# Cross-attention and feed-forward: the feed-forward weights are split during attention, kept in DRAM and loaded ready

## The chip, the cores and the metric

One core of a Trainium2 chip runs the whole kernel. The metric is the device time of one execution in microseconds (µs); of several executions the median is taken. The core's engines are named as the profile names them: PE (TensorE, matmuls; PEld is its weight load), DVE (VectorE), ACT (ScalarE), POOL (GpSimd), SP (SyncE, which here issues every DMA). Each engine runs its own list of instructions in order, and semaphores tie the lists together.

## The reference

Sixteen sequences of 512 tokens with 512 features go through a cross-attention on 77 context rows each, and then through a feed-forward network whose weights are int32 codes with a scale for each group of 128 rows.

```python
x = x + xattn(layernorm(x), ctx, ctx, mask, ...)        # 16 heads of 32, softmax over 77 keys
x = x + ffn(layernorm(x), ...)
# ffn(x):
h  = layernorm(x) * ln_gamma + ln_beta                  # [8192, 512]
w1 = (fc1_q - 128) * fc1_scales                         # [512, 2048], scale per group of 128 rows
y  = silu(h @ w1 + fc1_bias)
w2 = (fc2_q - 128) * fc2_scales                         # [2048, 512]
return x + 0.5 * (y @ w2 + fc2_bias)
```

## The kernel before, in words

Every fp32 operand of a matmul is split in two parts, `hi` (rounded to the format fp32r that PE takes) and `lo` (the rest), and a product is made in passes: hi by hi, lo by hi, hi by lo.

**Stage 1** (`keys_and_values`) makes the keys and values of all sequences and keeps them in DRAM.

**Stage 2** (`attention`) runs over the sequences b = 0 to 15, in bodies of four steps g = 0 to 3. The order of the work is written out by hand for each engine; bodies 0, 1, 14 and 15 are straight code and the others a loop over pairs. In a step PE transposes the probabilities (`transpose_p`, L916, three groups T0, T1, T2 through two banks), makes the scores (L907), the queries of the next sequence (L894), the output projection of the last (L942) and the weighted values (L930). ACT takes each hi part out of PSUM (`t_his` L650, `a_his` L670) and does the exponentials (L660). DVE subtracts for the lo parts (L743, L749), adds the mask, finds peaks and totals; it turns the mask into a bias once per sequence (`make_bias`, L724, at the end of step 0), takes the statistics of sequence b + 2 (L149) and finishes them (`layernorm`, L156 to L161, at the end of step 1). POOL multiplies the probabilities by the inverse totals (`norm`, L598) and adds the output bias (`add_bo`, L592). SP walks a list of loads and stores with waits between them: at the head of body b it loads a part of `res` and the `x` of sequence b + 2 (L141), and at its end it stores the finished rows (L549).

**Stage 3** (`feed_forward`) runs over the sequences again, each in 16 steps f = 0 to 15 over the hidden features. The codes are used as they are, since small integers are exact in fp32r: `fc1` multiplies h by the codes of `w[f]` into four banks `g_bank[k]`, one per scale group (L1589, L1592). ACT begins y with group 0 (`begin`, L1396), DVE adds groups 1 to 3 with their scales (`add_group`, L1490), ACT applies silu twice (L1404, L1405), POOL subtracts for the lo part of a (L1333). Two steps later PE does the second product, 128 columns of it with scaled weights (L1604) and 384 with codes (`fc2_codes`, L1620, L1623), which DVE or ACT and POOL scale and sum (L1505, L1413, L1345). The layernorm of the next sequence is made in between: statistics on DVE (`layernorms`, at the end of step 7), the rest on POOL (`finish_ln`, in step 8), h on ACT (L1147), transposes by PE (L1565) in steps 11 to 14, scaled by ACT (L1381) and split (L1389, L1325).

**The weights** are made in stage 3, under sequence 0. SP loads the int32 codes and the scales of slice f; DVE subtracts 128 (`dequantise`, L1104, L1106), ACT rounds (`split_hi`, L1152, L1154), POOL subtracts for the lo part of the codes (`code_lo`, L1137), DVE for that of the scaled columns (`split_lo`, L1111), and DVE takes the largest lo part of the codes (`peak_of_lo`, L1118). The first `UNDER` = 2 slices are made at the end of stage 2, the rest two steps ahead of use. In sequence 0 PE multiplies by the lo parts of the codes too (L1591, L1622). At its end the peaks are reduced over the partitions (L1365, on POOL); if all are zero, PE leaves these passes out of all later sequences:

```python
            start()
            body(0, 0, True)
            pe.wait_ge(lo_known, 1)
            used = pe.value_load(lo_used[0:1, 0:1], min_val=0, max_val=1)
            with pe.If(used != 0):
                others(True)
            with pe.Else():
                others(False)
```

Of the kernel before, what the change touches and what calls it, by code (L numbers as in the profile page):

```python
# [24 lines left out]
P = 128  # L25
# [19 lines left out]
NS = 3  # L45
DW = DM - NS * P
CODES = DM + NS * P
CODE_HI, CODE_LO = slice(0, CODES), slice(CODES, 2 * CODES)
W2_HI, W2_LO = slice(2 * CODES, 2 * CODES + DW), slice(2 * CODES + DW, 2 * CODES + 2 * DW)
# [18 lines left out]
AHEAD = 2  # L68
UNDER = AHEAD
LOADS = 4  # L70
# [380 lines left out]
def attention(nc, head, ff_head, x, mask, k_dram, v_dram, x2_dram, w_q, w_o, k_diag, v_diag):  # L451


    with ExitStack() as ctx:
# [18 lines left out]
        bias = sb("bias", [P, 2, TT, KEYS])  # L473
        score = ctx.enter_context(nc.psum_tensor("score", [P, TT, 512], F32))
# [11 lines left out]
        exp_done, totalled, inverted, normed = (sem(n) for n in ("exp_done", "totalled", "inverted", "normed"))  # L486
        block = ctx.enter_context(nc.Block())
# [18 lines left out]
        def _(sp):  # L506
            def load_x(b):
                if exists(b):
                    sp.wait_ge(t_full, ordinal("A3", b - 1) + 1)
                    head.load_x(sp, b)  # L510

# [40 lines left out]
            def start():  # L552
# [5 lines left out]
                load_v(0, 0)  # L558

            def body(b, par):  # L560
# [9 lines left out]
                if isinstance(b, int) and b == LAST:  # L570
                    sp.wait_ge(score_full, BATCH * KT)
                    ff_head.on_sync(sp)
                for t in range(3):
                    store_x2(b - 1, t)

            def end():
# [5 lines left out]
                for t in range(TT):  # L582
                    sp.wait_ge(x2_out[t], 16 * BATCH)

# [3 lines left out]
        def _(pool):  # L588
# [11 lines left out]

            def start():
                head.finish_ln(pool, 1)
# [23 lines left out]
        def _(act):  # L626
# [37 lines left out]

            def a_his(b, par, g):
# [7 lines left out]
            def start():  # L673
                for k in range(KT):
                    x_his(0, k)
                act.wait_ge(bq_done, 1)
                for g in range(3):
# [10 lines left out]
            def body(b, par):  # L688
                for g in range(KT):
# [29 lines left out]
        def _(dve):  # L719
# [1037 lines left out]
```

## Time and profile before

| | |
|---|---|
| median of 3 runs | 2078.79 µs (2074.39 to 2079.66) |
| the profiled execution | 2082.29 µs, span of its instructions 2080.5 µs |
| busy PE, DVE, ACT, POOL | 93%, 82%, 68%, 55% of the span |
| stage 2 | some 47 µs per sequence, to about 885 µs |
| stage 3 | from 884.81 µs; sequence 1 begins at 1017.71 µs, each later one takes some 70 µs |
| DMA | 124.77 MB, mean 60 GB/s |

Busy time is the union of the instructions of an engine. A row of the timeline gives the start in µs from the span's start, the duration, the engine (a q behind it: its sequencer), the line, the operation, what it writes and reads, its shape and how many were merged; in brackets stands the idle time in front of it and what ended it. "issue" is idle time in which the engine waited for nothing that the profile shows.

### The profile page before, as it was taken

To read this page: it belongs to the slowest core of one execution; us is meant where nothing else is said; L and a number is where in the kernel's file an instruction comes from. 1 tells how busy PE (TensorE), PEld (TensorE's weight loads), DVE (VectorE), ACT (ScalarE), POOL (GpSimd) and SP (SyncE) were. 2 spreads that over 40 slices of the span, in tenths; PEclk is the share of its full clock that TensorE was granted. 3 is DMA by queue.
4 is the path that set the end of the run, shared out by engine and by line. 5 is a ranking of instruction groups with operands and counts; after the bars stand their busy time and mean duration, and the time that the engine had idled before them with its cause. 6 is when DMAs were issued, how large, how long until landed. Compare 5 with 4: busy or idle time off the path is not lost.

```text
span 2080.5 us, 34063 instructions
## 1 busy us (share of the span) xinstructions
PE 1936.3 (93%) x9186; PEld 1558.0 (75%) x9186; DVE 1706.9 (82%) x2471; ACT 1406.8 (68%) x2920; POOL 1140.0 (55%) x889
## 2 busy tenths in 40 slices
PE   6678999999999999788799999999999999999998
PEld 6567888887888888655577877777778777777776
DVE  3478888888888888589689888988888888888887
ACT  3267766666676766365487778777877687777775
POOL 1022333233332323367487768777877777777776
PEclk9889999999999999999999999999999999999999
DMA  9812223322222222341001100110011011101100
GB/s 216 181 45 56 81 77 95 102 81 80 85 81 76 81 76 67 117 134 47 21 21 42 41 22 20 41 41 10 31 41 41 1 41 41 41 0 41 41 21 21
DMA packets 150506, 124.77 MB, mean 60 GB/s; under 512 B 89248, under 2 KB 105888, under 8 KB 150384
## 3 DMA queue, kind: packets, MB, share of 16 engines
q1 hardware_dynamic: 150384, 123.51, 20.5%
q14 instruction: 90, 0.74, 0.1%
q8 instruction: 32, 0.52, 0.1%
HBM read 79.83 MB, written 43.65 MB: 59 GB/s over the span
## 4 chain that ended last, share of the span: by engine, by line
PE 39%; DVE 9%; issue 5%; ACT 3%; POOL 1%; ACTq 0%; DVEq 0%; POOLq 0%
PE g_bank L1589 9%; PE g_bank L1592 8%; PE z_bank L1620 7%; PE z_bank L1623 7%; PE s_bank L1604 6%; DVE y L1490 5%; ACT y L1396 1%; PE g_bank L1565 1%; DVE z_sum L1505 1%; PE g_bank L1635 1%; DVE neg_mean L1099 1%; DVE stats L1084 1%; ACT z_part L1413 1%; DVE w L1111 0%; POOL hT L1325 0%
## 5 line engine op out<-in xcount | busy, mean ns | idle before, releaser
L1490 DVE SCALAR_TENSOR_TENSOR y<-g_bank,s_col,y 128x512 f32<-128x512 f32 x768 | 575.2, 749 | 146.0 <-ACT y L1396 111.7
L1589 PE MATMUL g_bank<-hT,w 128*128 128x512 f32 x1024 | 417.5, 408 | 34.8 <-DVE y L1490 19.5
L1345 POOL TENSOR_TENSOR z_sum<-z_sum,z_part 128x512 f32<-128x512 f32 x320 | 411.5, 1299 | 65.7 <-ACT z_part L1413 58.6
L1333 POOL TENSOR_TENSOR a<-y,a 128x512 fp32r<-128x512 f32 x256 | 331.3, 1294 | 191.5 <-ACT y L1405 181.0
L1592 PE MATMUL g_bank<-hT,w 128*128 128x512 f32 x1024 | 405.3, 396 | 0.0
L598 POOL TENSOR_TENSOR prob<-prob,inv 128x1232 f32<-128x1232 f32 x64 | 144.1, 2251 | 430.4 <-DVE inv L780 430.4
L1620 PE MATMUL z_bank<-a,w 128*128 128x512 f32 x768 | 312.8, 407 | 11.2 <-DVE z_sum L1505 9.9
L1413 ACT ACTIVATE z_part<-z_bank,s_col 128x512 f32<-128x512 f32 x320 | 210.3, 686 | 159.7 <-PE z_bank L1623 157.7
L1623 PE MATMUL z_bank<-a,w 128*128 128x512 f32 x768 | 304.0, 396 | 0.0
L1505 DVE SCALAR_TENSOR_TENSOR z_sum<-z_bank,s_col,z_sum 128x512 f32<-128x512 f32 x400 | 283.7, 742 | 4.9 <-PE z_bank L1623 4.7
L1589 PEld LDWEIGHTS g_bank<-hT,w 128*128 128x128 f32 x1024 | 193.2, 189 | 120.3 <-DVE y L1490 57.7
L660 ACT ACTIVATE prob<-prob,neg_peak 128x77 f32<-128x77 f32 x1024 | 274.9, 356 | 2.2 <-DVE neg_peak L772 2.2
L1396 ACT ACTIVATE y<-g_bank,b_col,s_col 128x512 f32<-128x512 f32 x256 | 198.1, 774 | 43.5 <-PE g_bank L1592 28.9
L1604 PE MATMUL s_bank<-a,w 128*128 128x512 f32 x768 | 223.4, 399 | 1.8 <-POOL a L1333 1.8
L1592 PEld LDWEIGHTS g_bank<-hT,w 128*128 128x128 f32 x1024 | 193.5, 189 | 40.5
L894 PE MATMUL work<-xT,w_q 128*128 128x512 f32 x768 | 197.9, 407 | 1.4 <-DVE xT L730 1.4
L942 PE MATMUL work<-w_o,aT 128*128 128x512 f32 x768 | 192.7, 400 | 4.8 <-DVE res L787 3.3
L1620 PEld LDWEIGHTS z_bank<-a,w 128*128 128x128 f32 x768 | 145.5, 189 | 46.3 <-DVE z_sum L1505 14.5
L1404 ACT ACTIVATE a<-y 128x512 fp32r<-128x512 f32 x256 | 160.6, 627 | 26.5 <-DVE y L1490 26.5
L942 PEld LDWEIGHTS work<-w_o,aT 128*128 128x128 f32 x768 | 144.5, 190 | 38.9 <-DVE res L787 3.8
L1604 PEld LDWEIGHTS s_bank<-a,w 128*128 128x128 f32 x768 | 144.3, 190 | 35.7 <-POOL a L1333 2.6
L1623 PEld LDWEIGHTS z_bank<-a,w 128*128 128x128 f32 x768 | 145.4, 189 | 30.6
(104 smaller groups left out, 3114.2 us busy)
## 6 DMA issues: line engine op xcount, KB each, us to landing
x_sb<-in_x SPq DMA_DIRECT2D x16, 1024.0 KB, 5.7
res<-in_x SPq DMA_DIRECT2D x64, 256.0 KB, 3.1
x_kept_dram<-res SPq DMA_DIRECT2D x64, 256.0 KB, 2.0
x<-x_kept_dram SPq DMA_DIRECT2D x16, 1024.0 KB, 5.2
out_x<-x SPq DMA_DIRECT2D x64, 256.0 KB, 2.4
k_kept_dram<-k_out SPq DMA_DIRECT2D x32, 154.0 KB, 6.7
k_diag<-k_kept_dram SPq DMA_DIRECT2D x64, 77.0 KB, 3.2
v_kept_dram<-v_out SPq DMA_DIRECT2D x9, 512.0 KB, 2.7
```

The costliest lines, as they stand in the source:

```text
L660: ins = nc.scalar.activation(tile, tile, ACT.Exp, scale=1.0, bias=neg_peak[:, g, t * HG + j:t * HG + j + 1])
L942: mm = nc.tensor.matmul(to[:, :], aT[:, par, s, g, t * P:(t + 1) * P], w_o[:, m, g, :], start=(i == 0 and g == 0), stop=(i == 2 and g == K ...
L1333: nc.gpsimd.tensor_tensor(a[:, f % 2, LO, :], y[:, f % 2, :], a[:, f % 2, HI, :].bitcast(F32), ALU.subtract).then_inc(a_lo, 1)
L1345: nc.gpsimd.tensor_tensor(z_sum[:, c + 1, :], z_sum[:, c + 1, :], z_part[part_of(f, c)][:, :], ALU.add).then_inc(z_added, 1)
L1413: nc.scalar.activation(z_part[part_of(f, c)][:, :], z_bank[c][:, :], ACT.Copy, scale=s2_col[:, c, f:f + 1]).then_inc(z_scaled, 1)
L1490: nc.vector.scalar_tensor_tensor(out=y[:, f % 2, :], in0=g_bank[k][:, :], scalar=s1_col[:, k, f:f + 1], in1=y[:, f % 2, :], op0=ALU.mult, ...
L1505: nc.vector.scalar_tensor_tensor(out=z_sum[:, c + 1, :], in0=z_bank[c][:, :], scalar=s2_col[:, c, f:f + 1], in1=z_sum[:, c + 1, :], op0=AL ...
L1589: nc.tensor.matmul(g_bank[k][:, :], w[f][:, hi], hT[par][:, HI, k, :], start=True, stop=False)
L1592: nc.tensor.matmul(g_bank[k][:, :], w[f][:, hi], hT[par][:, LO, k, :], start=False, stop=True).then_inc(g_full, 1)
L1604: mm = nc.tensor.matmul(s_bank[:, :], w[f][:, (W2_HI, W2_LO)[s]], a[:, f % 2, m, :], start=(f == 0 and i == 0), stop=(f == NF - 1 and i == 2))
L1620: nc.tensor.matmul(z_bank[c][:, :], w[f][:, hi], a[:, f % 2, HI, :], start=True, stop=False)
L1623: nc.tensor.matmul(z_bank[c][:, :], w[f][:, hi], a[:, f % 2, LO, :], start=False, stop=True).then_inc(z_full, 1)
```

## The change

- **In stage 2**, body b also makes slice f = b of the weights. SP loads the codes and a row of scales (`load_codes`) at the end of the body before; ACT and POOL make the four parts in a tile `made`; SP stores it to `w_dram` (`keep_made`). POOL gets `float_scaled` (128 x 128), `float_codes` (128 x 896), `scale_codes` (128 x 128), `lo_codes` (128 x 896), `lo_scaled` (128 x 128) and a small `gather_lo`; ACT gets `hi_codes` (128 x 896) in step 0, `hi_scaled` (128 x 128) in step 2 and `sum_lo` (128 x 896, absolute values with their sum) in step 3. DVE gets nothing.
- **At the end of stage 2** POOL reduces the sums over the partitions and sets `lo_used`, ahead of the layernorm of stage 3 and of the last four `add_bo`. DVE's and ACT's work on the first two slices goes.
- **Stage 3** loads the finished parts of each slice: hi parts and scaled columns (128 x 1152) for all slices first, with the load of sequence 1's rows behind the second of them, then all lo parts of the codes. DVE, ACT and POOL do nothing for the weights. PE knows `lo_used` before sequence 0.
- **Small layernorm work**: the three operations on [128, 4] behind the aggregation (L1096, L1097, L1099) go from DVE to POOL.
- The transposes of the next h come one or two places earlier in their steps and use `g_bank` 0, 0, 1, 1 instead of 0, 1, 2, 3; `begin` of a sequence's step 0 stands at the end of the body before on ACT, so ahead of the loop's branch.

```diff
 def attention(...):                      # SP
+            def load_codes(f):
+                if exists(f):
+                    sp.dma_start(codes[:, 0:DM], one(q2.rearrange("(f p) n -> f p n", p=P), f)
+                                 .rearrange("o p n -> (o p) n")).then_inc(codes_in, 16)
+                    sp.dma_start(codes[:, DM:2 * DM].rearrange("p (k n) -> p k n", n=P),
+                                 one(q1.rearrange("(k p) (f n) -> f p k n", p=P, n=P), f)
+                                 .rearrange("o p k n -> (o p) k n")).then_inc(codes_in, 16)
+                    sp.dma_start(s2_row[:, :], one(s2, f)[:, 0:DW].rearrange("o n -> (o n)").partition_broadcast(P)
+                                 ).then_inc(codes_in, 16)
+            def keep_made(f):
+                sp.wait_ge(code_lo, f + 1)
+                sp.wait_ge(s_lo, f + 1)
+                sp.wait_ge(lo_summed, f + 1)
+                sp.dma_start(one(w_dram, f).rearrange("o p n -> (o p) n").bitcast(F32),
+                             made[:, :].bitcast(F32)).then_inc(made_kept, 16)
             def body(b, par):
...
                 for t in range(3):
                     store_x2(b - 1, t)
+                keep_made(b)
+                load_codes(b + 1)
                                          # POOL
             def body(b, par):
                 norm(b, 1)
+                codes_ready(b)
+                gather_lo(b - 1, 1 - par)
+                float_scaled(b)
+                float_codes(b)
                 add_bo(b - 1, 0)
                 norm(b, 2)
+                scale_codes(b)
                 add_bo(b - 1, 1)
                 norm(b, 3)
+                lo_codes(b)
                 head.finish_ln(pool, b + 2)
                 add_bo(b - 1, 2)
                 norm(b + 1, 0)
+                lo_scaled(b)
                 add_bo(b - 1, 3)
             def end():
+                gather_lo(LAST, 1)
+                pool.wait_ge(any_lo, NF + 1)
+                nc.gpsimd.partition_all_reduce(lo_all[:, :], lo_any[:, :], P, RMAX).then_inc(all_lo, 1)
+                pool.wait_ge(all_lo, 1)
+                nc.gpsimd.tensor_scalar(lo_used[:, :], lo_all[:, :], 0.0, None,
+                                        ALU.is_gt).then_inc(ff_head.lo_known, 1)
                 ff_head.on_gpsimd(pool)
                 for t in range(TT):
                     add_bo(LAST, t)
-                for f in range(UNDER):
-                    ff_head.code_lo(pool, f)
                                          # ACT, at the end of step g
                     if g == 0:
                         a_his(b - 1, 1 - par, 3)
+                        hi_codes(b)
                     else:
                         a_his(b, par, g - 1)
+                    if g == 2:
+                        hi_scaled(b)
+                    if g == 3:
+                        sum_lo(b, par)
                                          # DVE, end
                 for t in range(TT):
-                    if t < UNDER:
-                        ff_head.dequantise(dve, t)
                     project(LAST, t)
-                    if t < UNDER:
-                        ff_head.split_lo(dve, t)
-                        ff_head.peak_of_lo(dve, t)

 def finish_ln(pool, b):
+            pool.wait_ge(own, b * 8 + 8)
+            nc.gpsimd.tensor_tensor(neg_mean[:, :], mean, minus_one[:, :], ALU.mult).then_inc(var_done, 1)
+            nc.gpsimd.tensor_scalar(var_eps[:, 0, :], var, EPS, None, ALU.add).then_inc(var_done, 1)
+            nc.gpsimd.tensor_scalar(var_eps[:, 1, :], var, 1.0 + EPS, EPS * EPS,
+                                    ALU.mult, ALU.add).then_inc(var_done, 1)

 def feed_forward(...):
-        TURN_H = {11: 2, 12: 2, 13: 3, 14: 4}
+        TURN_H = {11: 1, 12: 1, 13: 2, 14: 2}
+        BANK_H = (0, 0, 1, 1)
                                          # SP
-                for f in range(UNDER, LOADS):
-                    head.load_w(sp, f)
-                head.load_x2(sp, 1, 1, x2[1])
-                for f in range(LOADS, NF):
-                    head.load_w(sp, f)
+                for f in range(UNDER, NF):
+                    if f == NF // 4:
+                        head.load_x2(sp, 1, 1, x2[1])
+                    head.load_w(sp, f)
+                for f in range(NF):
+                    head.load_w_lo(sp, f)
                                          # PE
             start()
-            body(0, 0, True)
             pe.wait_ge(lo_known, 1)
             used = pe.value_load(lo_used[0:1, 0:1], min_val=0, max_val=1)
             with pe.If(used != 0):
-                others(True)
+                sequences(True)          # body(0, 0, lo) and then what others did
             with pe.Else():
-                others(False)
+                sequences(False)
```

## Rows read from the trace of the kernel before

**Rows 1.** The chain that ended last, by engine (the page)

```profile
PE 39%; DVE 9%; issue 5%; ACT 3%; POOL 1%; ACTq 0%; DVEq 0%; POOLq 0%
```

**Rows 2.** Windows: length, busy time (count) of PE, PEld, DVE, ACT, POOL, clock, DMA share, GB/s

```profile
454.00:501.00 47.00, 45.43 (x246) 38.38 (x245) 40.46 (x57) 32.04 (x93) 15.42 (x11) 1.00 0.28 84
...
457.00:461.00 4.00, 4.00 (x25) 3.55 (x24) 3.85 (x6) 3.82 (x14) 1.15 (x1) 1.00 1.02 364
...
888.00:1018.00 130.00, 96.07 (x378) 69.13 (x378) 106.50 (x140) 70.48 (x116) 82.64 (x59) 0.95 0.23 68
...
1158.00:1228.00 70.00, 68.91 (x308) 54.36 (x307) 61.43 (x93) 53.11 (x87) 53.76 (x46) 1.00 0.09 31
```

**Rows 3.** Timeline, the start of stage 3 and the change from sequence 0 to 1

```profile
884.81 3.32 PE L1565 MATMUL g_bank<-ident,h 128*128 128x128 f32 x16 [3.46 <-PEq L454]
...
1012.33 0.38 POOL L1365 PARTITION_ALL_REDUCE any_peak<-row_peak  x1 [5.68 <-issue]
...
1017.71 0.76 PE L1589 MATMUL g_bank<-hT,w 128*128 128x512 f32 x1 [10.15 <-issue]
...
1019.49 2.53 POOL L1345 TENSOR_TENSOR z_sum<-z_sum,z_part 128x512 f32<-128x512 f32 x2 [6.79 <-issue]
```

**Rows 4.** Timeline, stage 3: an undisturbed step, a loop turn, a step 8

```profile
1228.00 0.39 PE L1589 MATMUL g_bank<-hT,w 128*128 128x512 f32 x1
...
1229.86 0.87 PE L1604 MATMUL s_bank<-a,w 128*128 128x512 f32 x3
...
1231.04 0.78 ACT L1396 ACTIVATE y<-g_bank,b_col,s_col 128x512 f32<-128x512 f32 x1 [1.96 <-issue]
...
1266.49 1.26 DVE L1099 TENSOR_SCALAR neg_mean<-mv 128x4 f32<-128x4 f32 x1
...
1266.94 0.40 PE L1589 MATMUL g_bank<-hT,w 128*128 128x512 f32 x1
...
1270.60 0.63 PE L1604 MATMUL s_bank<-a,w 128*128 128x512 f32 x2
```

**Rows 5.** Groups by line: busy µs, mean ns of one, idle before

```profile
L743 DVE TENSOR_TENSOR pT<-tbank,pT 103x512 fp32r<-103x512 f32 (+1 forms) x192 | 125.5, 681 | 3.6 <-ACT pT L650 3.3
...
L1137 POOL TENSOR_TENSOR w<-w_f,w 128x896 fp32r<-128x896 f32 x16 | 34.3, 2141 | 29.6 <-ACT w L1152 29.6
...
L1152 ACT ACTIVATE w<-w_f 128x896 fp32r<-128x896 f32 x16 | 15.1, 942 | 6.0 <-DVE w_f L1104 6.0
```

**Rows 6.** Timeline, one body of stage 2, from its step 0 to step 2

```profile
454.81 0.41 SPq L141 DMA_DIRECT2D x_sb<-in_x  x1
...
456.28 1.08 ACT L650 ACTIVATE pT<-tbank 103x512 fp32r<-103x512 f32 x2
...
458.17 0.60 PE L916 MATMUL tbank<-ident,prob 128*102 128x128 f32 x4
...
465.63 1.98 DVE L724 TENSOR_SCALAR bias<-mask_sb 128x308 f32<-128x308 int32 x1
...
467.54 1.27 DVE L149 BATCH_NORM_STATS2 stats<-x_sb 128x6 f32<-128x512 f32 x2
...
477.06 2.25 POOL L598 TENSOR_TENSOR prob<-prob,inv 128x1232 f32<-128x1232 f32 x1 [8.30 <-DVE inv L780]
...
480.20 0.17 DVE L160 TENSOR_SCALAR var_eps<-mv 128x4 f32<-128x4 f32 x1
...
481.09 0.64 PE L916 MATMUL tbank<-ident,prob 128*102 128x128 f32 x4
```

**Rows 7.** Timeline, the end of stage 2

```profile
857.56 0.60 ACT L670 ACTIVATE aT<-work 128x512 fp32r<-128x512 f32 x1 [4.29 <-PE work L930]
...
862.24 2.10 POOL L1127 TENSOR_TENSOR rstds<-var_eps,minus_half 128x8 f32<-128x8 f32 x1 [14.72 <-DVE neg_mean L1099]
...
866.20 5.09 POOL L592 TENSOR_TENSOR res<-res,bo_row 128x512 f32<-128x512 f32 x4 [1.15 <-DMA res<-in_x]
...
875.86 5.49 PE L942 MATMUL work<-w_o,aT 128*128 128x512 f32 x12 [3.32 <-DVE res L787]
```

More of the change, by code:

```diff
@@ L663, in exps, with hi_codes, hi_scaled, sum_lo @@
                         ins.then_inc(exp_done, 1)
+            def hi_codes(f):
+                act.wait_ge(codes_in, f * 48 + 48)
+                wait(act, made_kept, f * 16)
+                nc.scalar.activation(made[:, CODE_HI], codes[:, DW:DW + CODES], ACT.Identity,
+                                     bias=minus_zero[:, 0:1]).then_inc(code_hi, 1)
+            def hi_scaled(f):
+                act.wait_ge(s_f, f + 1)
+                nc.scalar.activation(made[:, W2_HI], scaled[:, :], ACT.Copy).then_inc(s_hi, 1)
+            def sum_lo(f, par):
+                act.wait_ge(code_lo, f + 1)
+                wait(act, any_lo, f)
+                nc.scalar.activation(codes[:, DW:DW + CODES].bitcast(F32), made[:, CODE_LO].bitcast(F32), ACT.Abs,
+                                     accum_out=lo_sum[:, par:par + 1]).then_inc(lo_summed, 1)
             def a_his(b, par, g):
@@ L1375, in _, with scale_h @@
         def _(act):
-            def scale_h(b, k):
+            def scale_h(b, k, bank):
                 if exists(b):
@@ L1380, in scale_h @@
                     wait(act, h_lo, b * KT + (k - 1))
-                    nc.scalar.activation(h_f[:, k % 2, :], g_bank[k][:, :], ACT.Identity,
+                    nc.scalar.activation(h_f[:, k % 2, :], g_bank[bank][:, :], ACT.Identity,
                                          scale=gam[:, k:k + 1], bias=bet[:, k:k + 1]).then_inc(h_scaled, 1)
@@ L1461, in body @@
                         make_r(b, par, RES[f])
+                if exists(b + 1):
+                    begin(b + 1, 0)
             def end():
@@ L1523, in start @@
             def start():
-                head.dequantise(dve, UNDER)
+                pass
             def body(b, par):
                 for f in range(NF):
-                    add_group(b, f, 1)
-                    if first(b) and AHEAD <= f + 1 < NF:
-                        head.peak_of_lo(dve, f + 1)
-                    add_group(b, f, 2)
-                    if first(b) and f + AHEAD + 1 < NF:
-                        head.dequantise(dve, f + AHEAD + 1)
-                    add_group(b, f, 3)
+                    for k in range(1, KT):
+                        add_group(b, f, k)
                     if f == 2:
@@ L1578, in fc1 @@
                 if first(b):
-                    pe.wait_ge(c_lo, f + 1)
+                    pe.wait_ge(w_in[f], 16)
+                    if lo and f == 0:
+                        pe.wait_ge(w_lo_in, 16 * NF)
                 for k in range(KT):
-                    hi, lows = (slice(part.start + k * P, part.start + (k + 1) * P) for part in (CODE_HI, CODE_LO))
+                    hi, lows = (slice(part.start + (NS + k) * P, part.start + (NS + k + 1) * P)
+                                for part in (CODE_HI, CODE_LO))
                     group_used(*back(b, f, 1), k)
-                    if f and NEXT_H.get(f - 1) == k and exists(b + 1):
-                        pe.wait_ge(h_scaled, (b + 1) * KT + (k + 1))
+                    if f - 1 in NEXT_H and BANK_H[NEXT_H[f - 1]] == k and exists(b + 1):
+                        pe.wait_ge(h_scaled, (b + 1) * KT + (NEXT_H[f - 1] + 1))
                     if f == 3 and exists(b - 1):
@@ L1611, in fc2_codes @@
                 if exists(b):
-                    hi, lows = (slice(part.start + DM + c * P, part.start + DM + (c + 1) * P)
-                                for part in (CODE_HI, CODE_LO))
+                    hi, lows = (slice(part.start + c * P, part.start + (c + 1) * P) for part in (CODE_HI, CODE_LO))
                     if f or not first(b):
@@ L1663, in body, with sequences @@
                     turns(b, f, 4)
-            def others(lo):
+            def sequences(lo):
+                body(0, 0, lo)
                 body(1, 1, lo)
```

196 lines of the change are left out of this document (90 added, 106 removed).

## The prediction

> **What bounds the kernel now.** I read the chain that ended last first. PE has 39% of the span there and DVE 9%, in many short pieces [rows 1]: PE is the bound and DVE comes in where it is late. The windows say where. In attention PE is busy 45.43 of 47 µs, DVE 40.46, ACT 32.04, POOL 15.42 [rows 2]; so PE bounds it, POOL has 31 µs free, but each engine works in order, and an instruction at the wrong place can still hold PE. In a later feed-forward sequence PE is busy 68.91 of 70 µs. In feed-forward sequence 0 it is 96.07 of 130 µs: there the making of the weights and the third pass over the codes cost some 60 µs. The clock is full in all three apart from short stretches (0.95 in sequence 0). Then I read the timeline at each place that the change touches.
>
> **Sequence 0 of the feed-forward.** Today its start (PE's first transpose) is at 884.81 and sequence 1's first matmul at 1017.71 [rows 3]: 132.9 µs. After the change I build the same stretch from steps. An undisturbed `fc1` takes 1229.86 - 1228.00 = 1.86 µs for 8 matmuls [rows 4], 0.2325 each; a step of 17 matmuls is 3.95 µs. First come 16 transposes, of which PE's queue issues the last some 2.9 of their 3.32 µs in [rows 3], then the load of the flag and the branch. Today the reduction ended at 1012.71 and DVE's flag some 0.2 µs behind it, and the first matmul ran at 1017.71 [rows 3]: 4.8 µs. So the first matmul comes at 7.7 µs. This costs little, since the h parts that POOL makes for k = 0 to 3 are ready by then. Steps 0 to 2 have little or no second product and go at the pace of DVE's three adds: 9.5 µs, an estimate with half speed matmuls at the start in it. Steps 3 to 15 are 13 x 3.95 = 51.4, the transposes of the next h some 2, small waits 0.5: 54. Sum 71.2, gain 61.7; I take -60. Bounds: -52 (the first steps at half clock and waits for weights) and -63. Weights: a step needs 128 x 1152 x 4 B = 0.59 MB in 3.95 µs, 149 GB/s; the queues moved 364 GB/s with 2 KB rows [rows 2], so I price this wait at nothing; at half that rate it would still be nothing.
>
> **The gap at the end of sequence 0.** The 10.15 µs before 1017.71 [rows 3] are inside the 60. Behind it matmuls ran at half speed: the first took 0.76 instead of 0.39 [rows 3, 4], about 15 of them lost 0.19 each: -3.
>
> **The small layernorm work.** At the end of step 7 DVE's `neg_mean` on 4 columns took 1.26 µs [rows 4], where 0.17 is the price of such an operation beside an idle POOL (L160) [rows 6]: it waits for the POOL instruction that runs. DVE then adds late, and PE's next `fc1` takes 1270.60 - 1266.94 = 3.66 instead of 1.86 µs [rows 4]. Gone from DVE, this is 1.8 µs in each of sequences 1 to 14: -25. On POOL they add three of some 0.2 µs in front of `finish_ln`'s power; POOL is busy 54 of 70 µs [rows 2] and its next product is wanted two steps later. Bounds: -10 (DVE late again for another reason) and -27.
>
> **Loop turn and banks.** ACT's `begin` behind the loop's branch came 1.96 µs late [rows 4], with some 1.2 µs of PE waits behind it; ahead of the branch it is in time: 6 turns x 0.7 = -4 (0 to -7). The new places of the transposes leave ACT 1.4 µs (six matmuls) before `fc1` wants the bank, as much as before or more: 0 (±1 a sequence).
>
> **What attention pays.** All of this is new work on engines with room, so only its place counts.
> - `lo_codes` starts when POOL's `norm` ends, at 477.06 + 2.25 = 479.31, and takes 2.14 µs [rows 5, 6], to 481.45. DVE's L160 comes at 480.20 [rows 6] and, like L1099, would wait for POOL's instruction: +1.25 µs. Behind it in DVE's queue is the lo part of the transposed probabilities, for which PE's third group at 481.09 waits [rows 6]. PE has no other work: +1.2 µs.
> - `sum_lo` stands on ACT in front of `t_his` at 456.28 [rows 6]. An activation over 896 columns takes 0.94 µs [rows 5]; with the sum I take 1.2. DVE follows, and PE's third group at 458.17 [rows 6], is late by 0.7: today the first subtraction ends near 456.9 + 0.7 = 457.6 [rows 5, 6], 0.5 ahead.
> - `hi_codes` (0.94) falls where DVE is already 2 µs late by L724, which takes 1.98 µs at 465.63 [rows 6] waiting for `norm`: 0. In its place POOL will run `float_codes`, shorter, so L724 may end earlier: -0.4. No row shows that operation; `lo_codes`' 2.14 bounds it from above, ACT's 0.94 for the same columns [rows 5] from below; up to twice the first would cost nothing but this gain.
> - SP: `keep_made` waits for `sum_lo`, 3 µs behind today's turn of the body, and four issues of 0.6 µs follow; behind them in SP's queue stand `res` and `x`. So `x` is issued 5.5 µs late, at 460.3 instead of 454.81 [rows 6], behind a store of 1.05 MB and loads of 0.59 MB. With 0.26 MB of `res` and its own 1.05 MB, 2.9 MB at 364 GB/s [rows 2] is 8 µs from 458, and with 1 µs to land 467. DVE wants it at 467.54 [rows 6], which itself moves by 0.7. Just in time: 0.
>
> Sum 1.5 µs in each of some 15 bodies: +22. Bounds -5 and +60 (below).
>
> **The end of attention.** `gather_lo` can run when `sum_lo` is done: 857.56 + 0.6 + 1.2 = 859.4 [rows 7]. Then POOL pays what it pays around the reduction today: 5.68 µs before it, 0.38, and 6.79 before the next ordinary operation [rows 3], to 872.5. Flag, constants and the three small operations 1.2, the power 2.10 [rows 7], three more 0.6: 876.4, where today it is 865. The four `add_bo` (5.09) [rows 7] follow, so PE's third projection waits until 878.5 and the fourth until then too; after such a pause 12 matmuls take 5.49 µs, as at 875.86 [rows 7]. Then 2.9 for the fourth and 0.7 for DVE: 887.5, against 881.35 + 0.7 = 882.1 today; with the constants rounded up, +6. Bounds -3 (no second pause) and +9. The Trainium skill (GPSIMD Engine Reference, section 2.1 Instruction dispatch) charges the first call of a freshly loaded POOL library some 6 µs, which the 5.68 bears out. By that single charge the term would be about -1, and I follow the two rows.
>
> **Sum.** -60 - 3 - 25 - 4 + 22 + 6 = -64 µs. The profiled execution took 2082.3 (span 2080.5), 3.5 above the median of the runs; so I take the change from the median: 2078.8 - 64 = 2015 µs.
>
> **The rivals.**
> - **Attention pays double or more.** `x` has no slack by my sum. At two thirds of the rate, 243 GB/s, the 2.9 MB take 12 µs and land at 471, 3 µs late, and DVE, whose queue holds the a and p lo parts behind the statistics, hands that to PE. If the codes land after 467, `hi_codes` blocks ACT in front of `t_his` as well. 4 instead of 1.5 µs a body: 2015 + 37 = 2052. For it: 2.9 MB in one burst. Against: full rate in that very stretch [rows 2].
> - **POOL's and ACT's new work is free**, since DVE slips past POOL's boundaries, and the second pause hides: 2015 - 22 - 6 = 1987. For it: POOL idle 31 of 47 µs. Against: L1099 and L724 both waited.
> - **Less in the feed-forward**: DVE late for another reason or PE waits for weights: 2015 + 20 = 2035.
> - **The other side: POOL is too slow and holds the probabilities.** It waits for the codes (1.64 MB from 458 on at 364 GB/s, and 1 to land) until some 463.5, then has 0.3 + 2.1 + 1.3 µs before `norm` of group 2, done at 469.5; PE wants it at 478. Each µs beyond these 8 goes to PE in every body. It eats the gain when the new operations in front of `norm` take 12 to 13 µs longer than I think, `float_codes` six times `lo_codes`: 2015 + 64 = 2079 and up. The Trainium skill (GPSIMD Engine Reference, section 4.1 Engine selection) advises against POOL for elementwise work, about twice as slow for two inputs. By that rule alone the operations take twice DVE's time, which these 8 µs still hold.
> - **The change does not do what it says**: the flag comes out as used. Then 7 more matmuls a step, 7 x 0.2325 x 16 = 26 µs in each sequence: about 2430. The codes minus 128 are as exact as before: 1 in 100.
>
> **How the numbers follow.** Likeliest (own range 2000 to 2033): 0.60. Attention pays double: 0.16. Free: 0.10. Less in the feed-forward: 0.08. POOL too slow or the flag: 0.04 together, and 0.02 for something else that lengthens a body as much. 8 in 10 is held by 1990 to 2050. A measurement here tells 0.3% (6 µs) from no change. Faster 0.93, same 0.02, slower 0.05.
>
> **What would show it.** Right: sequence 0 some 71 µs from first transpose to sequence 1; no 10 µs gap; PE's `fc1` in step 8 at 1.9 µs; L160 at over 1 µs in attention; a body of 48.5 µs; two pauses of 6 to 7 µs on POOL at the end of attention, and stage 3 starting near 913. Wrong: L149 or L650 waiting for a DMA, PE idle before `transpose_p` by POOL, waits on `w` in sequence 0, or new DVE waits in steps 8 to 15.

## The result and the profile after

| | before | after |
|---|---|---|
| median (range) of 5 runs, µs | 2079.66 (2074.39 to 2082.97) | 2060.02 (2055.60 to 2063.53) |
| ratio to before, 95% interval | | 0.9903 (0.9880 to 0.9925) |
| span of the profiled execution, µs | 2080.5 | 2055.4 |

The kernel became 19.6 µs faster, where 64 were predicted, and 2060 lies outside the predicted range of 2000 to 2033. The two profiled spans differ by 25.1, and the account goes by these. It closes when each span is cut at three places: PE's first matmul of the scores, PE's first transpose of stage 3, and ACT's first activation of sequence 1.

| stretch | before | after | difference | predicted |
|---|---|---|---|---|
| start to first scores | 106.0 | 102.8 | -3.2 | 0 |
| first scores to stage 3 | 778.8 | 832.3 | +53.4 | +28 |
| stage 3 to sequence 1 | 134.1 | 75.4 | -58.8 | -60 |
| sequence 1 to the end | 1061.6 | 1045.0 | -16.5 | -32 |

The first line is no effect of the change: it lies between 99.3 and 108.5 in all the runs below. Two lines miss. The second splits into +46 from the first scores to those of sequence 15 and +7 behind them, the end of attention.

The chain that ended last, by engine, of the kernel after (the line that answers to [rows 1]):

```profile
PE 37%; POOL 7%; ACT 4%; issue 4%; DVE 1%; POOLq 0%; ACTq 0%; DVEq 0%
```

DVE's 9% became 1%, but POOL's 1% became 7%. This chain reaches back only to the start of stage 3 (884.6 µs before, 934.8 after), while its shares are of the whole span. So it says that POOL is the late engine of the feed-forward now, where a queue that had room was given work, and it says nothing of attention, where most of the loss lies.

The windows after, with the columns of [rows 2]: two stretches of attention, a later sequence, sequence 0.

```profile
490.00:540.00 50.00, 45.80 (x239) 38.39 (x238) 39.61 (x55) 33.93 (x96) 20.40 (x17) 0.97 0.37 107
592.00:641.00 49.00, 44.68 (x240) 37.40 (x239) 40.29 (x57) 33.29 (x96) 21.61 (x17) 1.00 0.39 114
1158.00:1228.00 70.00, 67.88 (x304) 53.48 (x303) 58.30 (x89) 52.99 (x86) 53.61 (x47) 1.00 0.09 31
937.00:1010.00 73.00, 66.83 (x281) 52.06 (x280) 52.61 (x79) 56.15 (x90) 53.40 (x47) 0.95 0.58 225
```

PE now idles some 4 of 49 to 50 µs in attention, where it idled 1.6 of 47. POOL is still idle for more than half of the time in attention, as expected: not how much work it has matters, but what waits at which place.

The timeline of one body of attention after, from its step 0 to step 2 (answers to [rows 6]):

```profile
579.04 0.94 ACT L771 ACTIVATE codes<-made 128x896 f32<-128x896 f32 x1
...
579.98 1.08 ACT L740 ACTIVATE pT<-tbank 103x512 fp32r<-103x512 f32 x2
580.31 0.33 SPq L539 DMA_DIRECT2D w_kept_dram<-made  x1
...
584.24 0.38 SPq L141 DMA_DIRECT2D x_sb<-in_x  x1
...
588.80 0.19 POOL L675 TENSOR_TENSOR lo_any<-lo_any,lo_sum 128x1 f32<-128x1 f32 x1 [11.91 <-DMA s_row<-in_fc_scales]
...
588.85 0.32 DVE L839 TENSOR_SCALAR bias<-mask_sb 128x308 f32<-128x308 int32 x1
...
592.20 1.29 DVE L149 BATCH_NORM_STATS2 stats<-x_sb 128x6 f32<-128x512 f32 x2 [3.04 <-DMA x_sb<-in_x]
...
594.73 0.64 PE L1026 MATMUL tbank<-ident,prob 128*102 128x128 f32 x4 [2.49 <-DVE pT L858]
...
603.95 2.12 POOL L655 TENSOR_TENSOR made<-made 128x896 fp32r<-128x896 f32 x1
...
604.88 1.21 DVE L160 TENSOR_SCALAR var_eps<-mv 128x4 f32<-128x4 f32 x1
...
606.81 0.64 PE L1026 MATMUL tbank<-ident,prob 128*102 128x128 f32 x4 [1.16 <-DVE pT L858]
```

Two things are to be seen. DVE's statistics wait 3.04 µs for `x`, and PE 2.49 behind them. Later `lo_codes` (L655) holds DVE's L160 for 1.21 µs, and PE waits 1.16. The second was predicted, the first was priced at nothing. POOL's own wait of 11.91 µs for the codes is the longest wait in the fence, but the runs below show that it is not what costs the time: with `x` in time it stays, and the body is short.

The issues of the kernel after: size of one and the median time to landing in µs.

```profile
x_sb<-in_x SPq DMA_DIRECT2D x16, 1024.0 KB, 7.8
w_kept_dram<-made SPq DMA_DIRECT2D x16, 1024.0 KB, 5.0
res<-in_x SPq DMA_DIRECT2D x64, 256.0 KB, 5.7
```

Before, `x` landed in 5.7 and `res` in 3.1.

The timeline of steps 8 to 10 of a later sequence after (answers to [rows 4]):

```profile
1254.38 0.20 POOL L1204 TENSOR_TENSOR neg_mean<-mv,minus_one 128x4 f32<-128x4 f32 x1
...
1255.34 1.67 POOL L1210 TENSOR_TENSOR rstds<-var_eps,minus_half 128x8 f32<-128x8 f32 x1 [0.17 <-POOL var_eps L1206]
...
1257.58 1.30 POOL L1414 TENSOR_TENSOR z_sum<-z_sum,z_part 128x512 f32<-128x512 f32 x1
...
1258.84 1.28 POOL L1402 TENSOR_TENSOR a<-y,a 128x512 fp32r<-128x512 f32 x1
...
1260.18 0.95 PE L1651 MATMUL s_bank<-a,w 128*128 128x512 f32 x3 [0.51 <-POOL a L1402]
1260.22 0.78 ACT L1460 ACTIVATE y<-g_bank,b_col,s_col 128x512 f32<-128x512 f32 x1 [0.21 <-POOL a L1402]
```

DVE's 1.26 µs for `neg_mean` [rows 4] is gone. In its place POOL's low part of `a` (L1402) comes at 1258.84, behind the layernorm and a side sum, and PE and ACT wait for it.

The timeline of the end of attention and the start of stage 3 after (answers to [rows 3, 7]):

```profile
910.38 0.38 POOL L705 PARTITION_ALL_REDUCE lo_all<-lo_any  x1 [5.77 <-issue]
918.09 0.26 POOL L707 TENSOR_SCALAR lo_used<-lo_all 128x1 int32<-128x1 f32 x1 [7.33 <-issue]
...
921.70 4.98 POOL L627 TENSOR_TENSOR res<-res,bo_row 128x512 f32<-128x512 f32 x4
...
923.81 7.68 PE L1052 MATMUL work<-w_o,aT 128*128 128x512 f32 x24 [8.84 <-DVE res L902]
...
935.01 3.44 PE L1611 MATMUL g_bank<-ident,h 128*128 128x128 f32 x16 [3.51 <-PEq L454]
...
943.41 0.77 PE L1638 MATMUL g_bank<-hT,w 128*128 128x512 f32 x1 [4.96 <-POOL hT L1394]
```

Both pauses of POOL are there, 5.77 and 7.33 µs, and PE's projections wait 8.84 behind them.

### The profile page after: what moved, and what is told of

Read it like the earlier page. It is cut to its first block, busy times and chain, and to the rows that moved or that the text cites. A ratio compares the mean times of both kernels' runs of the same rounds, so it can differ in the third digit from the quotient of the medians.

```text
span 2055.4 us, 34129 instructions
## 1 busy us (share of the span) xinstructions
PE 1897.8 (92%) x9080; PEld 1543.9 (75%) x9080; DVE 1615.5 (79%) x2357; ACT 1424.8 (69%) x2952; POOL 1206.3 (59%) x1021
## 4 chain that ended last, share of the span: by engine, by line
PE 37%; POOL 7%; ACT 4%; issue 4%; DVE 1%; POOLq 0%; ACTq 0%; DVEq 0%
PE g_bank L1638 7%; PE g_bank L1641 7%; PE z_bank L1669 7%; PE z_bank L1666 7%; PE s_bank L1651 6%; POOL a L1402 3%; POOL z_sum L1414 2%; PE g_bank L1611 1%; ACT y L1460 1%; PE g_bank L1681 1%; POOL rstds L1210 1%; ACT h L1224 1%; DVE y L1547 1%; ACT z_part L1477 1%; ACT y L1469 1%
## 5 line engine op out<-in xcount | busy, mean ns | idle before, releaser
L1402 POOL TENSOR_TENSOR a<-y,a 128x512 fp32r<-128x512 f32 x256 | 332.4, 1298 | 195.3 <-ACT y L1469 182.6
L1638 PE MATMUL g_bank<-hT,w 128*128 128x512 f32 x1024 | 406.4, 397 | 5.2 <-POOL hT L1394 5.0
L1641 PE MATMUL g_bank<-hT,w 128*128 128x512 f32 x1024 | 405.8, 396 | 0.0
L1004 PE MATMUL work<-xT,w_q 128*128 128x512 f32 x768 | 202.7, 415 | 1.5 <-DVE xT L845 1.5
L1651 PEld LDWEIGHTS s_bank<-a,w 128*128 128x128 f32 x768 | 141.1, 188 | 54.5 <-POOL a L1402 22.9
L1004 PEld LDWEIGHTS work<-xT,w_q 128*128 128x128 f32 x768 | 146.8, 198 | 32.3 <-DVE xT L845 1.8
L1026 PE MATMUL tbank<-ident,prob 128*103 128x128 f32 (+1 forms) x768 | 110.4, 281 | 63.0 <-DVE pT L858 62.4
L1468 ACT ACTIVATE a<-y 128x512 fp32r<-128x512 f32 x256 | 160.5, 627 | 11.4 <-PE z_bank L1669 6.8
```

Of the source, the lines that this page charges most:

```text
L1004: mm = nc.tensor.matmul(to[:, :], w_q[:, s, k, g * P:(g + 1) * P], xT[:, m, k, :], start=(i == 0 and k == 0), stop=(i == 2 and k == KT - 1))
L1402: nc.gpsimd.tensor_tensor(a[:, f % 2, LO, :], y[:, f % 2, :], a[:, f % 2, HI, :].bitcast(F32), ALU.subtract).then_inc(a_lo, 1)
L1638: nc.tensor.matmul(g_bank[k][:, :], w[f][:, hi], hT[par][:, HI, k, :], start=True, stop=False)
L1641: nc.tensor.matmul(g_bank[k][:, :], w[f][:, hi], hT[par][:, LO, k, :], start=False, stop=True).then_inc(g_full, 1)
L1651: mm = nc.tensor.matmul(s_bank[:, :], w[f][:, (W2_HI, W2_LO)[s]], a[:, f % 2, m, :], start=(f == 0 and i == 0), stop=(f == NF - 1 and i == 2))
```

## The experiments

A body's length below is the mean of ten, from PE's first matmul of the scores of sequence 4 to that of sequence 14: 46.92 µs before, 49.90 after. The loop's entry is the same from sequence 2 to 3, over the first body inside the loop: 47.2 before, 54.6 after.

### Is it the late x or the engines' new work?

**Store the codes early.** The two parts of the codes leave SBUF as soon as they exist, in the middle of a body.

```diff
-                sp.dma_start(one(w_dram, f)..., made[:, :]...)
+            def keep_codes(f):
+                sp.wait_ge(code_lo, f + 1)
+                keep_part(f, CODE_HI)
+                keep_part(f, CODE_LO)
...
+                store_x2(b - 1, 0)
+                keep_codes(b)
```

> The two parts of the codes are stored as soon as they are made, in the middle of a body; only the 0.13 MB of the scaled columns are left for its end. The same bytes move. Theory A (x lands late because 2.9 MB stand in one burst, which moves at about 250 GB/s): 0.92 MB leave the burst, x lands some 3.7 us earlier, the 3.04 us in which the statistics wait for it go, and with them PE's 2.6 us at the first transpose of the second group (the same wait was 1.2 in the kernel before); a body of 50.3 becomes 48.7, the whole some 2035 us (ratio to before 0.979). Theory B (the new instructions on POOL and ACT hold PE, the transfers are hidden): no change, 2060 us (0.990).

Measured: 2048.87 µs, ratio 0.9867 (0.9846 to 0.9889). A body is 48.57, so 1.3 of the 3.0 µs went. But DVE still waited for `x` 12 times, 19.9 µs in all (13 times and 34.6 in the kernel after). It was issued 3.3 µs behind the last store instead of 3.9, and still took 7.6 to land. Theory A had the right object and only half of the reason.

**Low codes behind the power.** `lo_codes` and `finish_ln` change places in POOL's body.

```diff
-                lo_codes(b)
                 head.finish_ln(pool, b + 2)
+                lo_codes(b)
```

> POOL makes the low part of the codes behind the power of the layernorm, not ahead of it, so DVE's two operations on 4 columns run beside an idle POOL. If the 1.21 us of the first of them is what PE loses at its third group of the second half (1.31 us against 0.27 before), a body loses 1.0 us: about 2045 us (ratio 0.983), whatever theory holds for x. Rival: the product of the next group, now 0 to 2 us later on POOL, or another DVE operation of 4 columns takes the wait over: 2060 us (0.990).

Measured: 2046.44 µs, ratio 0.9843 (0.9829 to 0.9856); a body is 49.05. The expected 1.0 is 0.85, and nothing took the wait over.

**The transfers alone.**

```diff
-                nc.gpsimd.tensor_scalar(made[:, CODE_LO]..., codes[:, DW:DW + CODES], ...
+                nc.gpsimd.tensor_scalar(made[:, LO8]..., codes[:, DW:DW + 8], ...
```

The other new operations are cut to 8 columns in the same way.

> All transfers, waits and instructions of the new kernel stay, but each new operation of attention works on 8 columns instead of 896 or 128 (the weights beyond them are zeros, set once at the start, so the output is not the reference's). Theory A (x late): most of the loss in attention stays, a body of about 49 us against 46.9 before, and the whole some 2038 us. Theory B (engine work): a body goes back to 47 us, and the whole to some 2010 us.

Measured: 2030.73 µs, ratio 0.9761 (0.9745 to 0.9778); a body is 48.06 and the loop's entry 52.6. With nearly no engine work 1.1 of the 3.0 µs a body and 5.4 of the 7.4 at the entry stay, and DVE still waits 26.7 µs for `x`. Neither theory alone holds. Of the other 1.8 a body the waits at `lo_codes` and `sum_lo` make some 1.3; the rest was not taken apart.

**x first, and the codes early.** The remaining 0.13 MB and the next codes are issued behind `x`.

```diff
                 load_res(b - 1, 0)
                 load_x(b + 2)
+                if not (isinstance(b, int) and b == 0):
+                    keep_made(b - 1)
+                    load_codes(b)
...
-                keep_made(b)
-                load_codes(b + 1)
```

> As the run that stores the codes early, and besides x and the first res are issued ahead of the scaled columns' store and the codes of the next block. Theory A (x late): that run took DVE's wait for x away in three bodies of four, but x still came 9 us after its issue at the turns of the loop, behind 0.7 MB and three to five issues. With nothing ahead of it x lands before 10 us of the body in each one: all bodies near 48.2 us, the one at the loop's entry 48 instead of 52.7, about 2035 us (ratio 0.979 against 0.987). Rival: the codes now land later, POOL and ACT wait for them in front of the probabilities, and as much is lost there: no better than 2049 us.

Measured: 2027.29 µs, ratio 0.9736 (0.9724 to 0.9749). Every body from sequence 3 on is 47.59 to 47.65, the entry 49.2, and no wait for `x` is left. The gain is larger than expected, since the body fell below the 48.2 that was expected.

**The order alone.** The same move in the changed kernel, with the store whole and late as it was.

> As the changed kernel, but x and the first res are issued ahead of the store of the whole block and of the next codes; the store is not split and not early. If the order alone is the cause of the late x, bodies go to 47.6 us as with the early store (2027 us, ratio 0.974). Rival: the codes, now behind x and 1.18 MB of store, land some 4 us later than POOL and ACT get them today, and hold the activation of the transposed probabilities and the product of the third group: bodies of 48.5 to 50, 2040 to 2060 us.

Measured: 2021.86 µs, ratio 0.9739 (0.9720 to 0.9759); a body is 47.77, the entry 49.4. Splitting and moving the store was not needed. The timeline of a body of this run:

```profile
598.99 0.41 SPq L141 DMA_DIRECT2D x_sb<-in_x  x1
...
601.22 0.36 SPq L539 DMA_DIRECT2D w_kept_dram<-made  x1
...
609.85 0.19 POOL L677 TENSOR_TENSOR lo_any<-lo_any,lo_sum 128x1 f32<-128x1 f32 x1 [11.97 <-DMA s_row<-in_fc_scales]
...
610.14 1.27 DVE L149 BATCH_NORM_STATS2 stats<-x_sb 128x6 f32<-128x512 f32 x2
...
611.20 1.03 ACT L761 ACTIVATE made<-codes,minus_zero 128x896 fp32r<-128x896 int32 x1
...
623.67 1.18 DVE L160 TENSOR_SCALAR var_eps<-mv 128x4 f32<-128x4 f32 x1
...
625.57 0.64 PE L1028 MATMUL tbank<-ident,prob 128*102 128x128 f32 x4 [1.18 <-DVE pT L860]
```

The store stands behind `x`, and DVE takes `x` without a wait 11.15 µs after its issue. POOL still waits some 12 µs for the codes: the codes needed no hurry. L160 is held as before (1.18 µs, PE 1.18 behind it), so in a body the two causes are separate. With `x` in time a body is still 0.85 µs longer than before the change, and 2.1 of the 3.0 µs were the late `x`.

### Where the feed-forward's gain went

**The layernorm part alone**, put into the kernel before.

```diff
-            nc.vector.tensor_scalar(neg_mean[:, :], mean, -1.0, None, ALU.mult).then_inc(var_done, 1)
+            nc.gpsimd.tensor_tensor(neg_mean[:, :], mean, minus_one[:, :], ALU.mult).then_inc(var_done, 1)
```

and the two operations on `var_eps` with it.

> The kernel before with one part of the change alone: the three small layernorm operations of the feed-forward on POOL. As predicted (a later product of POOL is wanted two steps on) it gives 25 us: ratio 0.988. By what the trace after shows, POOL's low part of a in step 9 comes 0.6 us late and holds PE's s_bank and ACT's start of y, and PE loses about 1.3 of the 1.8 us again in each sequence: some 7 us, ratio 0.9965. If the waits on DVE come back in another form, no change.

Measured: 2068.13 µs, ratio 0.9946 (0.9933 to 0.9960): 11 to 12 µs, less than half of the 25. Sequence 1 to the end took 1046.7 instead of 1061.6. Step 9 of this run shows the same new wait, without anything else of the change:

```profile
1264.33 1.28 POOL L1335 TENSOR_TENSOR a<-y,a 128x512 fp32r<-128x512 f32 x1
...
1265.67 0.96 PE L1606 MATMUL s_bank<-a,w 128*128 128x512 f32 x3 [0.57 <-POOL a L1335]
1265.71 0.78 ACT L1398 ACTIVATE y<-g_bank,b_col,s_col 128x512 f32<-128x512 f32 x1 [0.26 <-POOL a L1335]
```

A pair of sequences inside the loop took 140.4 µs before, 138.5 here and 138.6 after. So all that the feed-forward gains inside the loop comes from this part, and the moved `begin` and the new banks gave nothing in sum. Taken from PE's first `fc1` matmul of a step to that of the next, PE's step 9 fell from 5.74 to 3.95 µs, the 1.8 of the prediction, and its step 10, which takes the product of POOL's step 9, rose from 3.96 to 4.77.

**The low part of a first, and the activation ahead of the turn.**

```diff
+                    if f != NEXT_NORM + 2:
                         add_z(*back(b, f, 3))
                     a_los(*back(b, f, 1))
+                    if f == NEXT_NORM + 2:
+                        add_z(*back(b, f, 3))
...
+                activate(b, NF - 1)
                 if exists(b + 1):
                     begin(b + 1, 0)
```

> Only the feed-forward differs from the changed kernel: in step 9 POOL makes the low part of a ahead of the side sum, and ACT's activation of step 15 stands in the same sequence, ahead of the start of the next one. Theory: these are the two places at which POOL's low part of a is late (0.68 and 0.62 us of PE waits a sequence, 0.97 to 1.66 us a turn of the loop). With both gone sequences go from 69.3 to about 68.0 us, 14 x 1.0 + 6 x 1.2: some 20 us less, 2040 us (ratio 0.981). Rival: the side sum, now later, holds DVE or ACT, or PE waits for the next product in order: 2060 us.

Measured: 2056.62 µs, ratio 0.9880 (0.9866 to 0.9894). The time alone hardly tells this from the kernel after. The trace does: every sequence is 68.2 µs, at a turn or not, and sequence 1 to the end took 1034.0 instead of 1045.0, 11 µs less and not the 20 of the expectation. PE's step 10 is back at 3.97 µs, but its step 2, which took 5.71 µs away from a turn, takes 6.28 now: PE waits there 0.35 µs for DVE's `y` in front of the `z_sum` transposes. Why the new order lengthens that step was not tried. In POOL's step 9:

```profile
1259.10 1.29 POOL L1402 TENSOR_TENSOR a<-y,a 128x512 fp32r<-128x512 f32 x1
...
1261.02 0.86 PE L1655 MATMUL s_bank<-a,w 128*128 128x512 f32 x3
```

The low part is done 0.6 µs ahead of PE. At the turn, in the kernel after, ACT's activation of step 15 came late, behind `begin` and the branch:

```profile
1218.53 0.63 ACT L1468 ACTIVATE a<-y 128x512 fp32r<-128x512 f32 x1 [2.39 <-PE z_bank L1669]
...
1219.82 1.28 POOL L1402 TENSOR_TENSOR a<-y,a 128x512 fp32r<-128x512 f32 x1 [2.01 <-ACT y L1469]
...
1221.15 0.96 PE L1651 MATMUL s_bank<-a,w 128*128 128x512 f32 x3 [0.81 <-POOL a L1402]
```

That is where the turn's gain went: `begin` is in time there, and the activation behind it takes its place as the late one. With the activation ahead of the turn a sequence with a turn fell from 70.2 to 68.2 µs.

### The end of attention and the branch

**The flag last.** `ff_head.on_gpsimd` and the four `add_bo` stand ahead of the reduction.

> At the end of attention POOL does the layernorm and the four sums for the residual first and reduces the flag behind them. Theory: the two pauses of 5.8 and 7.3 us hold the last projections now; behind the sums they lie beside PE's last projections and first transposes. Stage 3 starts some 8 us earlier, and the flag comes before PE asks for it: 2052 us (ratio 0.987). Rival: the flag, some 14 us behind the last sum, comes later than PE's transposes and only moves the wait: 2058 us or no change.

Measured: 2061.40 µs, ratio 0.9900 (0.9882 to 0.9917), not to be told from the kernel after. From the scores of sequence 15 to stage 3 it took 92.1 instead of 96.5 µs (89.3 before). Half of the expected 8 came:

```profile
923.42 0.38 POOL L708 PARTITION_ALL_REDUCE lo_all<-lo_any  x1 [5.74 <-issue]
931.40 0.26 POOL L710 TENSOR_SCALAR lo_used<-lo_all 128x1 int32<-128x1 f32 x1 [7.60 <-issue]
932.16 3.65 PE L1611 MATMUL g_bank<-ident,h 128*128 128x128 f32 x16 [10.10 <-PEq L454]
```

The projections do not wait any more, but the stage ends only when every engine has, and PE now waits 10.10 µs there for POOL's second pause.

**The near arm.** The arm without the third passes, which is the one that runs, stands first, right behind PE's compare.

```diff
-            with pe.If(used != 0):
-                sequences(True)
+            with pe.If(used == 0):
+                sequences(False)
...
```

> The two arms of PE's branch change places, so the one that is run stands right behind the compare. The compare took 7.26 us with the longer first arm (16 sequences' loop and ends) in between and 3.72 us before. If the time is that of the jump over the first arm, the compare falls to under 1 us, the first matmul of stage 3 comes some 6.5 us earlier, and POOL's low part of h becomes the next wait at some 4 us behind the first transpose: 4 us less, ratio 0.988. Rival: the price is of the branch whichever way it goes: no change (0.990).

Measured: 2052.36 µs, ratio 0.9886 (0.9865 to 0.9907): by the time alone not told from the kernel after. In the trace the first matmul comes 3.88 µs behind the first transpose instead of 8.40 and waits for POOL's low part of `h`, as expected:

```profile
925.55 3.47 PE L1611 MATMUL g_bank<-ident,h 128*128 128x128 f32 x16 [3.54 <-PEq L454]
929.43 0.47 PE L1638 MATMUL g_bank<-hT,w 128*128 128x512 f32 x1 [0.41 <-POOL hT L1394]
```

Stage 3 to sequence 1 took 72.4 instead of 75.4 µs. PE's compare took 0.08 µs here, and 7.26 in the kernel after. The jump over the other arm now stands behind the whole loop, at 2035.52 µs, and took 3.48 µs there.

### All causes undone

**Everything above but the near arm.**

> All at once: codes stored early, x first, the low part of the codes behind the power, the flag last, the low part of a first in step 9 and the activation ahead of the turn. If the causes are separate their gains add: x 25, the power 13, the flag 8, the feed-forward 20: 2060 - 66 = 1994 us (ratio 0.959). If the two causes in attention share a wait, some 2005 us (0.964). Above 2015 us a cause would be missing from the account.

Measured: 1999.33 µs, ratio 0.9602 (0.9590 to 0.9615), 5 µs from the expected sum of 1994. The parts of that sum were not all right by themselves: alone, `x` and the early codes gave more than their 25, the feed-forward 11 of its 20 and the flag 4 of its 8. A body is 46.66, less than before the change; a sequence 68.2.

**The flag on DVE**, as the last operation of its attention program.

```diff
+                dve.wait_ge(all_lo, 1)
+                nc.vector.tensor_scalar(lo_used[:, :], lo_all[:, :], 0.0, None,
+                                        ALU.not_equal).then_inc(ff_head.lo_known, 1)
...
```

POOL's own wait for the reduction and its flag operation go.

> As the version with all causes undone, and DVE writes the flag. There the end of attention waited for POOL: the last sum for the residual ended 8 us before stage 3 began, with the reduction and the pause of 7.2 us ahead of POOL's next ordinary operation in between. With the flag on DVE that pause falls behind the turn of the stages, beside PE's branch: stage 3 starts 7 us earlier, 1992 us (ratio 0.9565 against 0.960). Rival: POOL's first low part of h pays the pause and holds the first matmul instead: 1999 us.

Measured: 1993.18 µs, ratio 0.9596 (0.9578 to 0.9614); the intervals do not tell it from the run without. Scores of sequence 15 to stage 3 took 85.3 instead of 92.7 µs, but the rival came true for most of it:

```profile
874.51 0.38 POOL L720 PARTITION_ALL_REDUCE lo_all<-lo_any  x1 [5.66 <-issue]
...
876.82 3.65 PE L1627 MATMUL g_bank<-ident,h 128*128 128x128 f32 x16 [3.52 <-PEq L454]
...
887.77 2.49 POOL L1406 TENSOR_TENSOR hT<-h_f,hT 128x512 fp32r<-128x512 f32 x2 [12.89 <-issue]
889.17 0.76 PE L1654 MATMUL g_bank<-hT,w 128*128 128x512 f32 x1 [8.70 <-POOL hT L1406]
```

POOL has to pay the second pause somewhere, and the first matmul is now 12.35 µs behind the first transpose.

**With the near arm as well.**

> The same with the two arms of PE's branch in the other order too. If the jump costs, the first matmul then waits for POOL's pause alone, at about 7 us behind the first transpose instead of 8: 1 to 2 us less than the run without it. If the branch costs the same either way: no difference.

Measured: 1991.35 µs, ratio 0.9592 (0.9575 to 0.9609): no difference. The first matmul is 12.74 µs behind the first transpose, since POOL's pause covers the branch whichever arm is near. This is the fastest version, with the one before it: 4.1% less than the kernel before, where the change gave 1.0%.

## Why the prediction was wrong

The direction held and the mechanisms of most steps did; two priced steps failed: `x` "Just in time: 0", which cost 35 µs, and the small layernorm work, which gave 10 less than its 25. The loop turn gave 4 less, too. These are more than the 39 to 45 µs that are missing, since the rest of attention's bodies cost some 11 µs where 22 were predicted.

- **What bounds the kernel: read too widely.** I took the chain's 39% of PE and 9% of DVE [rows 1] for the whole kernel. It starts at 884.6 µs, with stage 3. So it held nothing on attention, and there only the windows and the timeline could tell.
- **Sequence 0: right.** -58.8 against -60. No wait for `w` and no gap of 10 µs. My sum of 71.2 µs came out as 74.5: the first matmul 8.4 µs behind the first transpose instead of 7.7, steps 0 to 2 11.6 instead of 9.5, the rest 54.5 instead of 54. The branch took 7.26 µs where I had carried over 3.72 unseen inside the 4.8.
- **Half speed behind the gap, -3: half of it.** Sequence 1 to the end gained 14.9 µs with the layernorm part alone and 16.5 with the whole change; the 1.6 between them lie in sequence 1, which took 71.6 µs from PE's first `fc1` matmul to the next sequence's before, 69.9 with the layernorm part alone and 68.1 after. The granted clock at its start was 0.54 (1018 to 1022 µs), 0.61 (1013 to 1017) and 1.00 (1009 to 1013).
- **`x`, "Just in time: 0": wrong, and the largest miss.** The move of the issue was right: it stands 4.3 µs behind ACT's `t_his` (579.98, 584.24), where it stood 1.5 ahead of it [rows 6]: 5.7 later, predicted 5.5. Two things were not. The landing took 8.0 µs (584.24 to 592.20), predicted 6.7: the windows 580 to 584, 584 to 588 and 588 to 592 moved 231, 227 and 389 GB/s, a mean of 282, and I had put the 364 of one window of plain loads [rows 2] on a burst with a store and a transfer of the codes. And DVE asked for `x` at 589.16 (592.20 - 3.04), 9.2 µs behind `t_his`, where it had asked 11.3 behind it [rows 6]. Most of this is the gain at L724: 1.98 µs became 0.32. I had written it down, as 0.4 only, and did not take it off the slack of the transfer behind it. With the landing as I had it `x` would still have been 1.8 late. The order alone gives back 2.1 µs a body and 5 at the entry; all bodies together took 700.9 instead of 735.8 µs.
- **`lo_codes` holding L160: right.** 1.21 µs, PE 1.16 behind it; undone, 0.85 a body alone and 0.97 with `x` in time. The Trainium skill (Advanced Engine Details and Errata, section VectorE Performance Modes) says that the second port of VectorE is shared with GpSimd, so that instructions in its two-port modes and GpSimd's block each other, and lists tensor_scalar among those that have such modes and tensor_tensor not. By that rule L160 waits and the subtraction in front of it (L864, L749 before) does not, and the trace agrees: 0.17 and 1.21 µs for the same L160 beside an idle and a busy POOL, and 0.69 µs for the subtraction either way.
- **`sum_lo`: right in kind, too dear.** 0.94 + 0.19 µs, PE 0.25 behind it and not 0.7. With `x` in time a body is 0.7 to 0.9 longer than before, predicted 1.5.
- **The end of attention: right.** +7.2 against +6, with both pauses. The second pause (7.33) is also what decides against the reading with one charge, by which the term would have been -1. The Trainium skill (GPSIMD Engine Reference, section 2.1 Instruction dispatch) charges some 6 µs to the first call of freshly loaded code, and the first pause (5.77) agrees.
- **The small layernorm work, "its next product is wanted two steps later": wrong.** The stall of DVE is gone as predicted, but -15 came and not -25 (the part alone, in the trace). I had counted how busy POOL is (54 of 70 µs) and not in which order: the layernorm's 3.2 µs and a side sum of 1.3 stand ahead of the low part of `a`, which PE wants 0.5 to 0.7 sooner. Of the 1.8 µs that PE's step 9 gained, step 10 lost 0.8 again, and some 1.0 in each of 14 sequences makes nearly all of the measured -15.
- **Loop turn and banks, -4: wrong, 0.** The activation of step 15 stayed behind the branch and became the late one.
- **The rivals.** "Attention pays double or more" named the cause, the place (L149) and nearly the rate (243 GB/s against 282), with 2052 µs; I gave it 0.16. Together with "less in the feed-forward" it gives 2072, and the time lies between. I had written that `x` has no slack by my sum and then priced it at the edge: a term at zero slack has a one-sided error, and the likeliest value was not zero. The two rivals were also not exclusive, and the range held no case in which both come true.

## What to carry to other kernels

A transfer that is "just in time" by your sum is late: price it at its wait under the lowest rate that the trace shows for such a burst, and take every gain that you book for the engine that asks for it off its slack. In a queue, put what is asked for first ahead of what merely can go (here three moved lines were worth more than the whole change had brought). And the idle share of an engine says nothing of lateness: for each instruction added to its queue, name the next product behind it and when it is wanted.

## What the hardware showed unexpected

- **A far arm of a branch costs microseconds, and more while data move.** PE's compare took 0.08 µs in the two runs where the arm right behind it was taken, and 3.3 to 7.8 µs when it had to jump over an arm. The Trainium skill (Runtime: NRT & Kernel Launch, section Instruction fetch mechanics) says that a taken branch to a target outside the prefetched window must fetch it by DMA first. The trace agrees: in every one of the long compares the queue for instructions moved one packet of 16 KB. The length of the arm is not what sets the time. The jump over six sequences (the loop's two counted once) took 6.7 to 7.8 µs at the start of stage 3 in ten runs, where the loads of the weights moved 300 to 330 GB/s, and the jump over the same six took 3.48 and 3.32 µs in the two runs with the near arm, at the end, at 48 and 31 GB/s. Over five, at 4 GB/s, it took 3.72 and 3.73. The packet started some 1.0 µs into the compare in the quiet cases and 4.3 to 5.4 beside the loads. That it stands behind the loads fits all 14 runs; no run moves the loads away from the branch.
- **POOL pays a reduction twice, wherever it stands**: 5.5 to 6.1 µs ahead of it and 6.8 to 8.9 ahead of its next ordinary operation. With that operation behind the turn of the stage, beside the loads of the weights, it was 11.0 and 11.4 µs from the turn on.
- **One input was not cheaper than two on POOL**: `float_codes`, 896 columns of integers made into floats, took 2.45 µs, the subtraction with two inputs 2.12. With 128 columns it was the other way, 0.32 against 0.46. Whether the integers make the difference was not tried.
